# Expert-weight splits moved out of the preparation, and the softmax sums and scatters shared out anew

**Profiler page.** The page is one execution under the profiler, slowest core; times in us unless marked ns, Lnnn a source line. Parts: engine busy times, 40 slices in busy tenths (PEclk is TensorE's granted clock), DMA queues, the critical chain, the costliest instruction groups (busy, mean ns, idle before and its releaser), DMA issues.

```text
span 502.9 us, 15091 instructions
## 1 busy us (share of the span) xinstructions
PE 454.9 (90%) x4992; PEld 319.2 (63%) x4992; DVE 414.6 (82%) x884; ACT 346.6 (69%) x864; POOL 375.0 (75%) x394
## 2 busy tenths in 40 slices
PE   1677879999999999988999999998999989999987
PEld 1356445665656646558989999974765656657644
DVE  6998987778898898858787888875899888898865
ACT  3776467776777877847777777755676777687664
POOL 4546388888888888717777777758798888988962
PEclk9695899999999999989999999998999999999999
DMA  8993823564574886796887988825474566657422
GB/s 242 316 223 120 269 70 96 131 129 114 161 203 109 200 254 212 214 252 209 256 255 233 282 266 260 253 69 114 96 146 124 121 130 138 138 115 145 93 73 65
DMA packets 82826, 86.74 MB, mean 172 GB/s; under 512 B 10608, under 2 KB 66384, under 8 KB 82768
## 3 DMA queue, kind: packets, MB, share of 16 engines
q1 hardware_dynamic: 78672, 77.60, 56.9%
q0 software_dynamic: 4096, 8.40, 6.8%
HBM read 38.61 MB, written 22.04 MB: 121 GB/s over the span
## 4 chain that ended last, share of the span: by engine, by line
PE 60%; DVE 13%; DMA 6%; issue 6%; SPq 6%; ACT 6%; POOL 1%; another core or an unknown queue 0%; ACTq 0%; DVEq 0%
PE psum L1271 8%; PE psum L1236 7%; PE psum L1255 7%; DVE negm L979 5%; PE psum L1394 5%; PE psum L1313 4%; DMA stk<-mT 4%; SPq L325 4%; PE psum L1286 4%; PE psum L1377 3%; PE psum L1395 3%; PE psum L1378 3%; PE psum L1379 3%; PE psum L1184 3%; PE psum L1186 2%
## 5 line engine op out<-in xcount | busy, mean ns | idle before, releaser
L707 ACT ACTIVATE prob<-psum 128x512 f32<-128x512 f32 x256 | 150.2, 593 | 97.8 <-PE psum L1255 74.9
L979 DVE TENSOR_REDUCE negm<-psum 128x2 f16<-128x512 f32 x256 | 170.7, 682 | 43.4 <-PE psum L1236 37.1
L627 POOL TENSOR_TENSOR padd<-prob 128x512 f32<-128x512 f32 x104 | 126.7, 1218 | 34.3 <-ACT prob L707 26.1
L1236 PE MATMUL psum<-stk 96*128 96x256 f16 x512 | 101.0, 279 | 11.0 <-DVE negm L979 9.5
L575 POOL TENSOR_TENSOR padd<-xTl,padd 128x512 f16<-128x512 f32 x71 | 82.2, 1158 | 36.0 <-DVE padd L1089 36.0
L1255 PE MATMUL psum<-stk 97*128 97x256 f16 x512 | 97.7, 274 | 7.5 <-DMA stk<-mT 5.0
L777 ACT ACTIVATE xTl<-psum,xn_all 128x128 f32<-128x128 f32 x284 | 80.9, 368 | 27.8 <-POOL padd L575 19.4
L593 POOL DMA_INDIRECT xsort<-xn_all,pos x64 | 67.6, 1056 | 14.1 <-issue 13.7
L607 POOL DMA_INDIRECT xn_all<-ysort,pos x64 | 65.7, 1026 | 14.0 <-issue 7.7
L1236 PEld LDWEIGHTS psum<-stk 96*128 96x128 f16 x512 | 41.7, 98 | 53.1 <-DVE negm L979 26.2
L1271 PE MATMUL psum<-prob,vt 128*32 128x256 f32 x1024 | 70.1, 390 | 1.2 <-ACT prob L707 1.1
(11 more groups left out here) (164 smaller groups left out, 879.6 us busy)
## 6 DMA issues: line engine op xcount, KB each, us to landing
stk<-split SPq DMA_DIRECT2D x192, 128.0 KB
xn_all<-wsplit SPq DMA_DIRECT2D x71, 258.0 KB, 4.3
xsort<-oT SPq DMA_DIRECT2D x9, 512.0 KB, 4.9
xTh<-xsort SPq DMA_DIRECT2D x18, 256.0 KB, 4.0
ysort<-xTh SPq DMA_DIRECT2D x18, 256.0 KB, 3.8
out<-acc SPq DMA_DIRECT2D x15, 256.0 KB
acc<-x SPq DMA_DIRECT2D x3, 1024.0 KB, 7.5
xn_all<-W SPq DMA_DIRECT2D x12, 256.0 KB
```

What stands on the lines that cost most here:

```text
L627: nc.gpsimd.tensor_tensor(padd[:, bb, hs], prob[:, bb, hs, 0, :], prob[:, bb, hs, 1, :], ALU.add).then_inc(pool_add, 1)
L707: nc.scalar.activation(prob[:, bb, h, :, :].rearrange("p a c -> p (a c)"), bank[st_bank(u, n)], ACT.Exp, scale=SCALE).then_inc(act_exp, 1)
L979: V.tensor_reduce(negm[:, k % 2, col:col + 2], bank[n % 2].rearrange("p (a c) -> p a c", a=2), AX.X, ALU.max, negate=True).then_inc(dve_ma ...
L1236: ins = mm(bank[n % 2][:, qc * T:(qc + 1) * T], stk[0:96, s, 1, h, t0 + qc * P:t0 + (qc + 1) * P], stk[0:96, s, 0, h, t0:t0 + T], start=Tr ...
```

**Timings so far.**

| what | value |
|---|---|
| time, median of 3 runs | 505.52 us (504.38 to 508.14) |
| the profiled execution's own time | 504.73 us |
| span in the profile | 502.9 us |
| TensorE busy | 454.9 us (90%) |
| VectorE busy | 414.6 us (82%) |
| GpSimd busy | 375.0 us (75%) |
| ScalarE busy | 346.6 us (69%) |
| mean granted TensorE clock | 0.966 of full |

**Computes.**

```
xn = layernorm(x)                                 # x: 32 x 256 x 128
q  = (xn @ Wq.T)                                  # 8 heads of 32
k, v = (xn @ Wkv_down.T) @ Wk_up.T, (xn @ Wkv_down.T) @ Wv_up.T
attn = softmax(q @ k.T * 32**-0.5) @ v @ Wo.T
idx  = mod(floor(xn @ wr + br), 8)
ffn  = relu(xn @ W1[idx] + b1[idx]) @ W2[idx] + b2[idx]
out  = x + attn + ffn
```

**Patch.** The two early expert splits, their loads and their stores are taken out of the preparation; all eight experts are split in units 6 to 13. The scaling of the biases goes from ScalarE and VectorE to GpSimd. In the preparation ScalarE normalises four blocks before its first evacuation, the second unit's keys and queries are projected into two other banks, statistics and scale are taken at other places, and GpSimd waits for fewer of its own steps in `variance`. In the first half of the units GpSimd adds two pairs of heads and not three; TensorE sums the other pair's two key halves itself. Six scatters per unit are sent in units 2 to 7 and four from unit 8, where there were five in units 2 to 10 and four in 11 to 13.

```diff
-    WSTEP = (8, 10)
-    EARLY = len(WSTEP)
-    LATE_AT = {2: 7, 3: 9, 4: 10, 5: 11, 6: 12, 7: 13}
+    LATE_AT = {e: 6 + e for e in range(E)}
...
@@ SyncE
-                if u == 6:
+                if u == 5:
                     for par in range(2):
                         sp.wait_ge(pool_scat[par], 128)
-                        load_late(EARLY + par)
+                        load_late(par)
...
-            for e in range(EARLY):
-                load_weights(e)
...
-                if j == 3:
-                    for e in range(EARLY):
-                        store_weights(e)
@@ GpSimd, variance
-                step(TT(lnb[:, 0, ch], me, mo, ALU.subtract))
-                step(TT(lnb[:, 1, ch], lnb[:, 0, ch], lnb[:, 0, ch], ALU.mult))
-                step(TT(lnb[:, 5, ch], me, mo, ALU.add))
+                go(TT(lnb[:, 0, ch], me, mo, ALU.subtract))
+                go(TT(lnb[:, 5, ch], me, mo, ALU.add))
                 step(TT(lnb[:, 2, ch], m2e, m2o, ALU.add))
+                go(TT(lnb[:, 1, ch], lnb[:, 0, ch], lnb[:, 0, ch], ALU.mult))
...
+            def biases():
+                pool.wait_ge(dve_set, 1)
+                TS = nc.gpsimd.tensor_scalar
+                step(TS(b2_f[32:32 + E], b2_f[32:32 + E], WS, None, ALU.mult))
+                step(TS(b2s[0:E, :], b2_f[0:E], WS, None, ALU.mult))
+                TS(b1c[:], b1c[:], WS, None, ALU.mult).then_inc(pool_bias, 1)
...
@@ GpSimd, scatters and additions
-                return (1, 3, 5, 7) if 11 <= u < 14 else (0, 1, 3, 5, 7)
+                return (0, 1, 3, 4, 5, 7) if u < 8 else (1, 3, 5, 7)
...
-                    if u < NU - 2 and n in (1, 3, 5, 6)[:3 + u // (NU // 2)]:
+                    if u < NU - 2 and n in ((1, 3, 5, 6) if u >= NU // 2 else (1, 3)):
@@ ScalarE, preparation
-            norm(0)
-            norm(1)
-            norm(2)
+            for s in range(4):
+                norm(s)
+            evac(0)
...
-                    cast(b1c[:], b1c[:], WS)
-                    cast(b2s[0:E, :], b2_f[0:E, :], WS)
-                    cast(b2s[32:32 + E, :], b2_f[32:32 + E, :], WS)
...
-                    k_high(1, 1)
-                    q_high(1, 1)
                     root(2)
+                    k_high(1, 1, 1)
+                    q_high(1, 1, 0)
...
-                if s in WSTEP:
-                    expert_weights(WSTEP.index(s))
@@ VectorE, preparation and units
-                low(b2s[32:32 + E, :], b2_f[32:32 + E, :], b2s[32:32 + E, :], WS)
...
-                            if u in (6, 8) and n == 6:
-                                tile_experts(u // 2 - 3)
+                            if u in (4, 5) and n == 6:
+                                tile_experts(u - 4)
...
-                if s in WSTEP:
-                    weights_low(WSTEP.index(s))
@@ TensorE, sums and preparation
-                    pe.wait_ge(pool_add, u * 4 - NU // 2 + 2 * bb + 2 if half else u * 3 + bb + 2)
+                    if half or bb == 0:
+                        pe.wait_ge(pool_add, u * 4 - NU + 2 * bb + 2 if half else u * 2 + 2)
                     if bb == 1:
                         pe.wait_ge(dve_add, u + 1)
-                for h in range(HG):
+                split_heads = 2 if bb == 1 and not late and not half else 0
+                for kc in range(2):
+                    for h in range(split_heads):
+                        mm(bank[4 + bb][h * HD:(h + 1) * HD, T:2 * T], ones[:, 0:HD], prob[:, bb, h, kc, :],
+                           start=(kc == 0), stop=(kc == 1))
+                for h in range(split_heads, HG):
                     ins = mm(bank[4 + bb][h * HD:(h + 1) * HD, T:2 * T], ones[:, 0:HD], padd[:, bb, h, :],
                              start=True, stop=True)
...
-                    pe.wait_ge(dve_kl, 1)
-                    proj_k(1, 0, 1)
-                    pe.wait_ge(dve_ql, 1)
-                    proj_q(1, 0, 1)
+                    proj_k(1, 0, 1, 1)
+                    proj_q(1, 0, 1, 0)
```

More of the change, by code:

```diff
@@ L104, in attention_moe_block @@
         padd_f = padd[:, :, :, :].rearrange("p a b c -> p (a b c)")
[L106 to L109, removed]
         wq_f, wkup_f, wvup_f = prob_f[:, 1024:1280], prob_f[0:R, 1280:1536], prob_f[0:R, 1536:1792]
@@ L164, in attention_moe_block @@
         sp_zero = sem("sp_zero")
-        sp_w = [sem(f"sp_w{i}") for i in range(2)]
-        sp_ws = [sem(f"sp_ws{i}") for i in range(2)]
         sp_wf = sem("sp_wf")
@@ L172, in attention_moe_block @@
         pool_const = sem("pool_const")
-        dve_wl = sem("dve_wl")
         pool_var = sem("pool_var")
+        pool_bias = sem("pool_bias")
         dve_oh = sem("dve_oh")
@@ L177, in attention_moe_block @@
         pool_cum = sem("pool_cum")
-        act_w = sem("act_w")
         act_cast = sem("act_cast")
@@ L285, in _ @@
             load_x(3)
[L287 to L290, removed]
             def store_zeros(i):
@@ L298, in load_late @@
                 i = e % 2
-                if e >= EARLY + 2:
-                    sp.wait_ge(dve_lw, e - EARLY - 1)
+                if e >= 2:
+                    sp.wait_ge(dve_lw, e - 1)
                 sp.dma_start(lraw[i][:, 0:F], W1[e]).then_inc(sp_lw[i], 16)
@@ L306, in store_late @@
                 i = e % 2
-                sp.wait_ge(dve_lw, e - EARLY + 1)
+                sp.wait_ge(dve_lw, e + 1)
                 sp.dma_start(wsplit[e, :, 0:F], lout[i][:, 0:F]).then_inc(sp_ls[i], 16)
                 sp.dma_start(wsplit[e, :, W1E // 2:], lout[i][:, F:2 * F]).then_inc(sp_ls[i], 16)
[L311 to L314, removed]
             def load_max(w, k):
@@ L347, in load_w2 @@
                 sp.wait_ge(pool_scat[g % 2], 128 * (g // 2 + 1))
-                if e >= EARLY:
-                    sp.wait_ge(sp_ls[e % 2], 32 * ((e - EARLY) // 2 + 1))
+                sp.wait_ge(sp_ls[e % 2], 32 * (e // 2 + 1))
                 sp.dma_start(wf32[:, e * F:(e + 1) * F], wsplit[e, :, W1E // 2:]).then_inc(sp_wf, 16)
             def early_weights(u):
-                if u == 6:
+                if u == 5:
                     for par in range(2):
                         sp.wait_ge(pool_scat[par], 128)
-                        load_late(EARLY + par)
+                        load_late(par)
                 if u - 1 in LATE:
@@ L413, in first_weights @@
                 for i in range(2):
-                    sp.wait_ge(sp_ls[i], 32 * ((E - EARLY) // 2))
+                    sp.wait_ge(sp_ls[i], 32 * (E // 2))
                 for t in range(NB):
@@ L444, in _ @@
             store_zeros(3)
-            sp.wait_ge(act_cast, 2)
+            sp.wait_ge(pool_bias, 1)
             sp.dma_start(wsplit[:, :, F:W1E // 2].rearrange("e p c -> p e c"),
@@ L483, in step, with go @@
                 pool.wait_ge(pool_const, c[0])
+            def go(ins):
+                c[0] += 1
+                ins.then_inc(pool_const, 1)
             step(nc.gpsimd.memset(ident[:], 0.0))
@@ L514, in variance @@
                 TT, TS = nc.gpsimd.tensor_tensor, nc.gpsimd.tensor_scalar
-                step(TT(lnb[:, 0, ch], me, mo, ALU.subtract))
-                step(TT(lnb[:, 1, ch], lnb[:, 0, ch], lnb[:, 0, ch], ALU.mult))
-                step(TT(lnb[:, 5, ch], me, mo, ALU.add))
+                go(TT(lnb[:, 0, ch], me, mo, ALU.subtract))
+                go(TT(lnb[:, 5, ch], me, mo, ALU.add))
                 step(TT(lnb[:, 2, ch], m2e, m2o, ALU.add))
+                go(TT(lnb[:, 1, ch], lnb[:, 0, ch], lnb[:, 0, ch], ALU.mult))
+                step(TS(lnb[:, 2, ch], lnb[:, 2, ch], 1.0 / D, None, ALU.mult))
+                go(TS(lnb[:, 0, ch], lnb[:, 5, ch], 0.5, None, ALU.mult))
                 step(TS(lnb[:, 1, ch], lnb[:, 1, ch], 0.25, EPS, ALU.mult, ALU.add))
-                step(TS(lnb[:, 2, ch], lnb[:, 2, ch], 1.0 / D, None, ALU.mult))
-                step(TS(lnb[:, 0, ch], lnb[:, 5, ch], 0.5, None, ALU.mult))
                 TT(lnb[:, 1, ch], lnb[:, 2, ch], lnb[:, 1, ch], ALU.add).then_inc(pool_var, 1)
@@ L533, in router_weights @@
                 step(nc.gpsimd.tensor_tensor(wr_s[:, 2:3], wr_d, wr_s[:, 1:2], ALU.subtract))
-            norm(0)
-            norm(1)
-            norm(2)
+            def biases():
[4 more added lines that the diff above has]
+                TS(b1c[:], b1c[:], WS, None, ALU.mult).then_inc(pool_bias, 1)
+                pool.wait_ge(pool_bias, 1)
+                step(nc.gpsimd.tensor_copy(b2s[32:32 + E, :], b2_f[32:32 + E]))
+                step(nc.gpsimd.tensor_tensor(b2s[32:32 + E, :], b2_f[32:32 + E], b2s[32:32 + E, :], ALU.subtract))
+            for s in range(4):
+                norm(s)
             router_weights()
-            for s in range(3, NSB):
+            biases()
+            for s in range(4, NSB):
                 if s in (8, 12):
@@ L661, in evac @@
                 nc.scalar.activation(xTh[:, s * SB:(s + 1) * SB], bank[2 + s % 3], ACT.Copy).then_inc(act_xTh, 1)
[L663 to L667, removed]
             def q_high(v, k, b=6):
```

(74 more changed lines are left out.)

**Predicted.** VectorE was taken to pace the preparation, GpSimd and TensorE to be nearly full in the first half of the units. 505.5 - 4 + 1 = 502.5 us, set at 502 for an earlier clock; range 498.5 to 506.

**After the run.** The kernel now needs 2.4% more time.

The changed kernel takes 518.74 us (median of 10 runs, 514.21 to 521.3) where the kernel before took 506.6 us in the same comparison: the ratio is 1.0235, with a 95% interval of 1.0196 to 1.0274. It is slower by about 2.3%, and the interval begins just under 2%; 502 us had been forecast.

What follows compares the result with a forecast made beforehand.

Steps and rivals of the forecast that it cites:

- 2.6 + 7.6 = 10.2 us, no change: Units 2 to 7: GpSimd's two additions and six scatters fill a unit of about 10.1 us as before, no change.
- The clock: Shorter preparation: TensorE gets its clock back a little earlier, which may add to the gain; 502.5 us became 502.
- The preparation: Up to the first exponential: early splits leave the path, 3.3 us; bias work and second unit's projections give 1 us; minus 4 us.
- The units from 8 on: First half from unit 8: GpSimd lets go at 7.7 us, TensorE's sums and moved splits show in some six units; plus 1 us.
- The way named to a slower kernel: TensorE binds all 16 units at 0.43 us each, plus 7 us; preparation gives 3 us; 509.5 us; slower by over 1%: 0.07.

**Why the prediction was wrong.**

**The main cause.** In units 2 to 7 of the changed kernel four of six scatters go out directly behind another one, where an addition of GpSimd stood between most of them before. While they do, TensorE's signals reach ScalarE and VectorE late, up to 3.9 us after the modelled end of the matmul, and all engines wait. These six units take 78.9 us instead of 60.9: 18 us, more than the whole loss. TensorE's added matmuls are 2.4 to 2.6 us of these 18. A run in which only the order changed shows that the order alone can do it: the kernel before with its five scatters of each unit merely sent in rows took 529.06 us instead of 506.25. That the new preparation and the moved splits aren't behind it is shown by the changed kernel with scatters, additions and sums of the units put back (its splits from the second on one unit later): it took 507.52 us beside 504.66, with the six units in 62.3 us. In the changed kernel with its six scatters sent three and three instead of five and one, the six units took 72.9 us, so the order of the same work moved them by 6 us there. For the rest, five scatters in rows, without TensorE's new matmuls, made a unit of the kernel before as long (12.4 us) as six make one of the changed kernel (12.2 us sent three and three, 13.2 as they were), so it doesn't take six; that all of the rest is the order is argued from this.

**The step that failed** was "2.6 + 7.6 = 10.2 us, no change": six scatters at 1.27 us and two additions at 1.31 us fill GpSimd as five and three had, so a unit should stay at 10.1 us. It took 13.2. GpSimd's own times were right (1.08 us per scatter and 1.27 us per addition after). But a sum of busy times takes a scatter as a cost of GpSimd alone, and as the same wherever it stands. In these runs it is neither. GpSimd wasn't even the limit in these units afterwards: it waited 17.2 us of 78.9 for exponentials.

The Trainium skill, page "SBUF — State Buffer", section "Who interferes with whom", says that a DMA never contends with a compute engine. By that rule the place of the scatters would not have slowed the other engines; here it cost 22.8 us in a kernel in which nothing else was changed. The rule is on the ports of the on-chip memory, and the hold-up may take another way; the measurement decides.

**The clock went the other way.** The prediction hoped that TensorE would get its full clock back earlier, with a shorter preparation. Its rise to the full level (2.4 GHz) in the first unit came at 55.5 us, against 54.4 in the kernel before: no earlier. In units 2 to 7 the granted clock was 1.00 before; after it was 0.91 in each 20 us from 82 to 142 us. The trace has three stretches of 3.4 us at the lower level (1.2 GHz) there, each behind one or more stalls of TensorE (one of 3.38 us ended at 88.25 us, and the clock fell at 89.6). At half speed each costs at most 1.7 us, so at most 5 of the 18 us are such a consequence, by this estimate. In a stretch at the lower level a round of values took 1.94 us, at the higher one 1.07:

```profile
97.07 1.07 PE L1241 MATMUL psum<-prob,vt 128*32 128x256 f32 x16
...
103.70 1.94 PE L1241 MATMUL psum<-prob,vt 128*32 128x256 f32 x16
```

The Trainium skill, page "TensorE: Matmul & The Clock Gate", section "Part 1: The HAM clock gate", says that the engine's clock follows how busy it has recently been; that agrees with these falls behind stalls.

**The preparation** was mis-sized: 4 us were counted, and the profiles before and after give 1.4 us to the first exponential (52.2 to 50.8 us). The term was the sum of three pieces of the two early splits on the chain, 3.3 us, and a guess of 1 us for the rest. The splits left the chain, but other waits took their place, the first stack's transfer among them; the chain of the changed kernel has it:

```profile
25.54 3.51 DMA stk<-split
...
38.50 0.61 ACT xTh L652
39.13 0.69 DVE xTl L874
```

VectorE's work from 14 to 54 us fell only from 35.4 to 33.7 us, and from block to block the path still runs through TensorE's transposes, ScalarE's copy and VectorE's remainder. Three profiles with the old preparation have the first exponential at 52.2 to 54.8 us, five with the new one at 50.8 to 52.7: a gain of about 2 us, with as much spread.

**The units from 8 on** were sized about right: plus 1 us was forecast for the first half and plus 1.6 measured in units 8 to 14. The second half gave 3.1 us back, which the prediction didn't have. TensorE's second round takes the time that was said, too: its sums of four heads take 0.43 us and, with the second round, 0.85:

```profile
61.61 0.43 PE psum L1262 x8
...
65.77 0.20 PE psum L1259 x2
...
66.22 0.40 PE psum L1259 x4
```

This round runs from 65.77 to 66.62 us, the other heads' matmuls among it.

**The way named to a slower kernel**, that TensorE binds every unit and all pay 0.43 us, was not the one that was taken. These sums alone in the kernel before gave 508.0 us beside 504.66, 3.3 us by the medians, with a ratio of 1.0092 (1.0053 to 1.013). It is a real cost, less than the 7 us of that way, but in units 2 to 7 it is 2.4 us (63.3 against 60.9) of the 18; the changed kernel with only one round, the two heads' own sums left out, still took 516.4 us.

**What stays open** is the way of the hold-up: whether it is the short distance in time between scatters (1.27 us instead of about 2.5) or the work between them that matters, and what it is in the chip that holds TensorE up. As the ends of matmuls are modelled, the trace doesn't tell late signals from late matmuls. At 87.5 us the late signals come amid a scatter's own landing signals (16 of them within 0.3 us), but at 105.2 us of the kernel before with its scatters in rows they don't (2), so a common path isn't shown. Scatters held apart by waits alone were not tried.

**What to carry to other kernels.**

Don't price an indirect transfer of GpSimd by its busy time alone: look at what stands between two of them, and look at all engines while several go out in a row. An engine that is as full as before after work is exchanged one for another may still have an order that holds up its neighbours, so compare the units' own length, not only the sums of busy times. And where a re-ordering needs another one to work (here a split in every unit from 6 on, whose second one needs more than five scatters per unit by unit 7), price what the second costs before the first is counted as a gain.

**What had not been expected of the hardware.**

Signals of TensorE came in bunches: two for VectorE and two for ScalarE within 0.12 us at 87.5 us, for matmuls whose modelled ends lie 0.66 us apart and 3.4 to 3.9 us earlier. The scatters themselves move little in these microseconds: the DMA engines were busy for 0.25 of the time from 82 to 102 us in the changed kernel, and for 0.49 before. So neither the bytes nor the busy time of the transfers shows this hold-up.

The units 16 and 17, which the change leaves alone, take 20.1 us together in the changed kernel and 22.5 us before. The four kernels in which TensorE does the new sums have the shorter time, also those alone in the kernel before (20.1 us), and the four without them the longer one. What ties them together is not known.
